# Merged and respread loads, and a second tile started earlier, in a decoder layer with routed experts

### What is the reference?

```python
# x: 32 x 64 x 128 float32; D = 128
def attn(q, k, v):                      # 512 fixed keys and values
    scale = q[:, ::16].reshape(32, 512) # one scale per key, from x itself
    s = einsum('bsd,btd->bst', q, k) * scale[:, None, :]
    return einsum('bst,btv->bsv', softmax(s), v)
x = layernorm(x + attn(x, k, v))
# 16 heads of 8, RoPE on q and k, mask, keys and values from ctx
x = layernorm(x + xattn(x, ctx, ctx, mask, Wq, Wk, Wv, Wo, bo))
# top-1 of 8 experts, hidden 512, relu
x = layernorm(x + ffn(x, router_W, router_b, W1, b1, W2, b2))
```

### What does the change do?

The four loads of a tile become two, each with a semaphore of its own (x transposed; x and scale in one array). The weights of the projections come in one load and the two biases in another. Keys, x transposed and values stay on SyncE's queue; tile 0's x and scale and the identity matrix go on ScalarE's. The other constants are loaded after the weights. Experts are loaded one to a slot in slots 2 to 9, and the pages blanked by 23 stores, eight to a slot, in slots 8 to 10. The scores of tile 1 and their scaling are issued in slot 0, and its transposition and the copy of it ahead of tile 0's x1. Memsets of VectorE's set-up go ahead of the pipeline, and one warm-up product at the start goes away.

```diff
@@ SyncE
-                load(xt[a.place][:, :], x_t[:, bass.ts(a.index, P)], x_in[a.place])
-                load(xk[a.place][:, :], x_tok[bass.ts(a.index, P), :], x_in[a.place])
-                for n in range(2):
-                    load(scale_bc[a.place][n * S:(n + 1) * S, :],
-                         x_scale[bass.ds(a.index * 2 + n, 1), :].to_broadcast([S, T]), x_in[a.place])
+                load(xt[a.place][:, :], x_t[:, bass.ts(a.index, P)], xt_in[a.place])
+                load(xs_in_sb[a.place][:, :], x_and_scale[bass.ts(a.index, P), :], x_in[a.place])
...
-                    if isinstance(a.index, int) and a.index == 0:
-                        for dst, src in ((w_qk[:, 0, :], wq), (w_qk[:, 1, :], wk), (w_qk[:, 2, :], wq_swap),
...
-                            load(dst, src, proj_in)
-                    if isinstance(a.index, int) and 2 <= a.index < STAGES:
-                        for e in range(2 * (a.index - 2), 2 * (a.index - 1)):
-                            load_expert(e)
-                if a and a.index == STAGES + 1:
-                    sp.wait_ge(blank_ready, 1)
-                    sp.dma_start(pages.rearrange("(j p) c -> p j c", p=P),
-                                 spread(blank[:, :], 1, [P, FT, ROW])).then_inc(blanked, 16)
+                    if a.index == 0:
+                        load(w_sb[:, :], weights, proj_in)
+                        load(bias_bc[:, :], biases.to_broadcast([P, D + E]), proj_in)
+                        load(cst[:, C_COS:], consts[:, C_COS:], consts_in)
+                    if 2 <= a.index < 2 + E:
+                        load_expert(a.index - 2)
+                    for j in range(FT):
+                        if a.index == STAGES + 2 + j // 8:
+                            sp.wait_ge(blank_ready, 1)
+                            sp.dma_start(pages[j * P:(j + 1) * P, :], blank[:, :]).then_inc(blanked, 16)

             load(kt_sb[:, :], attn_kt, keys_in)
-            load_first(Tile(0, 0))
-            load(ident, consts[:, C_ID:C_ID + P], consts_in)
-            load(v_sb[:, :, :], attn_v, consts_in)
-            load(cst[:, C_COS:], consts[:, C_COS:], consts_in)
+            load(xt[0][:, :], x_t[:, 0:P], xt_in[0])
+            load(v_sb[:, :, :], attn_v, values_in)
             pipeline(slot)
@@ TensorE
+            def transpose_p(a):
+                if a.index == 0:
+                    pe.wait_ge(ident_in, 16)
+                pe.wait_ge(p_ready, a.done)
+                wait_before(pe, r1_ready, a)
...
+                for t in range(TB):
+                    mm = nc.tensor.transpose(ps_pt[:, t * P:(t + 1) * P], p_sb[:, t * P:(t + 1) * P], ident)
+                mm.then_inc(pt_ready, 1)
+
+            def keys_scores(a):
+                pe.wait_ge(xt_in[a.place], a.landed)
+                wait_before(pe, s_scaled, a)
+                nc.tensor.matmul(ps_s[:, :], xt[a.place][:, :], kt_sb[:, :], start=True,
+                                 stop=True).then_inc(s_ready, 1)
...
-                if a:
-                    pe.wait_ge(x_in[a.place], (a.group + 1) * 64)
-                    wait_before(pe, s_scaled, a)
-                    nc.tensor.matmul(ps_s[:, :], xt[a.place][:, :], kt_sb[:, :], start=True,
-                                     stop=True).then_inc(s_ready, 1)
-                    if isinstance(a.index, int) and a.index < 2:
-
-                        keep_warm(1, ps_bt[:, 0:BANK])
+                if a and a.index != 1:
+                    keys_scores(a)
+                if a and a.index == 0:
+                    keep_warm(1, ps_bt[:, 0:BANK])
+                    keys_scores(Tile(0, 1))
+                if a and a.index == 1:
+                    keep_warm(1, ps_bt[:, 0:BANK])
...
+                if a and a.index == 1:
+                    transpose_p(a)
                 if p:
                     pe.wait_ge(x1_ready, p.done)
                     nc.tensor.transpose(ps_x1t, x1[p.place][:, :], ident).then_inc(x1t_ready, 1)
...
-            keep_warm(2, ps_bt[:, 0:BANK])
+            keep_warm(1, ps_bt[:, 0:BANK])
             pe.wait_ge(keys_in, 16)
@@ ScalarE
+                if a and a.index == 1:
+                    copy_p(a)
                 if p:
                     act.wait_ge(x1t_ready, p.done)
...
+            act.dma_start(xs_in_sb[0][:, :], x_and_scale[0:P, :]).then_inc(x_in[0], 16)
+            act.dma_start(ident, consts[:, C_ID:C_ID + P]).then_inc(ident_in, 16)
             act.wait_ge(pool_setup, 2)
@@ VectorE
-                for n in range(2):
-                    cp = nc.vector.memset(vz[n][:, :, :], 0.0)
-                cp.then_inc(setup_done, 1)
...
-                if a:
+                if a and a.index != 1:
                     scale_scores(a)
...
-                if a:
+                if a and a.index != 1:
                     negate_max(a)
+                if a and a.index == 0:
+                    scale_scores(Tile(0, 1))
+                    negate_max(Tile(0, 1))
...
             nc.vector.memset(idle_sb[:, :], 0.0).then_inc(idle_set, 1)
+            for n in range(2):
+                cp = nc.vector.memset(vz[n][:, :, :], 0.0)
+            cp.then_inc(setup_done, 1)
@@ GpSimd
-                            pool.wait_ge(blanked, 16)
+                            pool.wait_ge(blanked, FT * 16)
```

More of the change, by code:

```diff
@@ L86, in spread, with decoder_kernel @@
     return ap.unsqueeze(axis).to_broadcast(shape)
-def decoder_kernel(nc, x_tok, x_t, x_scale, ctx_t, mask, attn_kt, attn_v, wq, wq_swap, wk, wk_swap, wv, wo, bo,
-                   router_w, router_b, w1, b1, w2, b2, consts, out):
+def decoder_kernel(nc, x_t, x_and_scale, ctx_t, mask, attn_kt, attn_v, weights, biases, w1, b1, w2, b2, consts, out):
     with ExitStack() as ctx:
@@ L109, in decoder_kernel @@
         v_sb = sb("v_sb", [P, TB, D])
[L110 to L115, removed]
+        w_sb = sb("w_sb", [P, 6 * D + E])
+        w_qk = w_sb[:, 0:4 * D].rearrange("p (n c) -> p n c", n=4)
+        w_v = w_sb[:, 4 * D:5 * D].rearrange("p (n c) -> p n c", n=2)
+        w_o = w_sb[:, 5 * D:6 * D]
+        r_w = w_sb[:, 6 * D:]
+        bias_bc = sb("bias_bc", [P, D + E])
+        bo_bc = bias_bc[:, 0:D]
+        r_b = bias_bc[:, D:]
         xt = [sb(f"xt{n}", [P, P]) for n in range(2)]
-        xk = [sb(f"xk{n}", [P, D]) for n in range(2)]
-        scale_bc = [sb(f"scale_bc{n}", [P, T]) for n in range(2)]
+        xs_in_sb = [sb(f"x_and_scale{n}", [P, D + T]) for n in range(2)]
+        xk = [both[:, 0:D] for both in xs_in_sb]
+        scale_bc = [both[:, D:] for both in xs_in_sb]
         s_sb = sb("s_sb", [P, T])
@@ L269, in decoder_kernel @@
         out_stored = [sem(f"out_stored{n}") for n in range(RING)]
+        xt_in = [sem(f"xt_in{n}") for n in range(2)]
         x_in = [sem(f"x_in{n}") for n in range(2)]
+        ident_in = sem("ident_in")
+        values_in = sem("values_in")
         ctx_in = [sem(f"ctx_in{n}") for n in range(2)]
@@ L393, in _ @@
                 sp.dma_start(xs[j][:, :], pages[j * P:(j + 1) * P, :]).then_inc(xs_in[j], 16)
-        CONSTS = 3 * 16
-        PROJ = 9 * 16
+        CONSTS = 16
+        PROJ = 2 * 16
         WEIGHTS = E * 4 * 16
@@ L455, in transpose_scores @@
                         mm.then_inc(bt_ready, 1)
+            def transpose_p(a):
[3 more added lines that the diff above has]
+                wait_before(pe, r1_ready, a)
+                if a.index == BATCHES[0][1] + STAGES - 1:
+                    pe.wait_ge(rank_copied, 1)
+                for t in range(TB):
[6 more added lines that the diff above has]
+                                 stop=True).then_inc(s_ready, 1)
             def slot(a, p, q, r, w, c):
@@ L527, in slot @@
                     pe.wait_ge(ao_ready, w.done)
-                    nc.tensor.matmul(ps_wo(w), ao[:, :], w_o[:, :], start=True, stop=True).then_inc(wo_ready, 1)
-                if a:
[L530 to L538, removed]
+                    nc.tensor.matmul(ps_wo(w), ao[:, :], w_o, start=True, stop=True).then_inc(wo_ready, 1)
+                if a and a.index != 1:
+                    transpose_p(a)
                 if p:
@@ L552, in slot @@
                         wait_before(pe, log_copied, c)
-                    nc.tensor.matmul(ps_log, x2t[:, :], r_w[:, :], start=True, stop=True).then_inc(log_ready, 1)
+                    nc.tensor.matmul(ps_log, x2t[:, :], r_w, start=True, stop=True).then_inc(log_ready, 1)
                 if r and q:
@@ L556, in slot @@
                 if a:
+                    if a.index == 0:
+                        pe.wait_ge(values_in, 16)
                     pe.wait_ge(pt_copied, a.done)
@@ L635, in _, with copy_p @@
         def _(act):
+            def copy_p(a):
+                act.wait_ge(pt_ready, a.done)
+                wait_before(act, o_ready, a)
+                nc.scalar.copy(pt_sb[:, :], ps_pt[:, :]).then_inc(pt_copied, 1)
             def copy_rank(b):
@@ L684, in slot @@
```

(43 more changed lines are left out.)

### What does the profiler show before the change?

The page is one execution under the profiler, slowest core; times in us unless marked ns, Lnnn a source line. Parts: engine busy times, 40 slices in busy tenths (PEclk is TensorE's granted clock), DMA queues, the critical chain, the costliest instruction groups (busy, mean ns, idle before and its releaser), DMA issues. The chain is left out here.

```text
span 235.0 us, 6711 instructions
## 1 busy us (share of the span) xinstructions
PE 202.2 (86%) x2209; PEld 149.4 (64%) x2209; DVE 173.7 (74%) x558; ACT 120.3 (51%) x360; POOL 89.7 (38%) x161
## 2 busy tenths in 40 slices
PE   6898899999999999999995999892297999999940
PEld 1364478568667568668664686471144999999930
DVE  0176697897888697888968998886631699999960
ACT  2224455455465355465382553560404688888720
POOL 1024432343252243252243563656450044455551
PEclk9999999999999999999997999996569899999995
DMA  4832777774399211211211010000114521111000
GB/s 140 257 105 68 194 217 216 216 202 127 82 202 151 70 40 61 87 46 41 85 53 39 20 42 0 27 25 23 35 34 101 119 57 33 34 36 32 31 17 0
DMA packets 25809, 19.79 MB, mean 84 GB/s; under 512 B 6679, under 2 KB 20764, under 8 KB 25776
## 3 DMA queue, kind: packets, MB, share of 16 engines
q1 hardware_dynamic: 24528, 17.25, 28.8%
q0 software_dynamic: 1248, 2.12, 2.8%
HBM read 15.70 MB, written 4.10 MB: 84 GB/s over the span
## 5 line engine op out<-in xcount | busy, mean ns | idle before, releaser
L1127 POOL DMA_INDIRECT out<-res,xs x23 | 22.4, 972 | 32.4 <-DVE res L1044 30.9
L1059 POOL TENSOR_SCALAR ve<-mv 128x1 f32<-128x1 f32 x32 | 6.2, 194 | 67.0 <-DVE mv L821 38.6
L803 DVE TENSOR_REDUCE sc_max<-ps_sc 128x16 f32<-128x1024 f32 x16 | 19.6, 1223 | 13.6 <-PE ps_sc L413 13.6
L667 ACT ACTIVATE p_sb<-s_sb,s_nmax 128x512 f32<-128x512 f32 x16 | 11.5, 721 | 31.7 <-DVE s_nmax L780 31.7
L709 ACT ACTIVATE kbd<-qkt,cst 128x128 f32<-128x128 f32 x64 | 20.4, 389 | 9.3 <-POOL qkt L1107 9.2
L613 PE MATMUL ps_sc<-w_sb,ht_sb 128*128 x184 | 25.0, 280 | 0.2 <-issue 0.2
L413 PE MATMUL ps_sc<-kbd,qkt 32*64 32x256 f32 x256 | 21.1, 398 | 4.1 <-ACT kbd L709 2.1
L613 PEld LDWEIGHTS ps_sc<-w_sb,ht_sb 128*128 128x128 f32 x184 | 23.1, 197 | 0.4 <-issue 0.4
L696 ACT ACTIVATE pbt<-ps_bt 128x512 f32<-128x512 f32 x32 | 17.4, 595 | 8.4 <-PE ps_bt L451 8.4
L1009 DVE TENSOR_SCALAR ht_sb<-ps_bt,near 128x128 f32<-128x128 f32 x46 | 13.9, 344 | 9.7 <-PE ps_bt L602 8.6
L466 PE MATMUL ps_s<-kt_sb,xt 128*128 128x512 f32 x32 | 18.6, 665 | 1.7 <-DMA scale_bc<-in_x_scale 1.7
(11 more groups left out here) (169 smaller groups left out, 483.1 us busy)
## 6 DMA issues: line engine op xcount, KB each, us to landing
scale_bc<-in_x_scale SPq DMA_DIRECT2D x32, 128.0 KB, 3.1
near_sb<-in_w SPq DMA_DIRECT2D x8, 256.0 KB, 3.2
w_sb<-in_w SPq DMA_DIRECT2D x8, 256.0 KB, 4.1
pages<-blank SPq DMA_DIRECT2D x1, 1495.0 KB, 12.0
xs<-pages SPq DMA_DIRECT2D x23, 65.0 KB, 2.1
xt<-in_x_t SPq DMA_DIRECT2D x16, 64.0 KB, 2.2
xk<-in_x_tok SPq DMA_DIRECT2D x16, 64.0 KB, 2.6
ct<-in_ctx_t SPq DMA_DIRECT2D x16, 64.0 KB, 1.9
```

The lines of the kernel that those rows point to most:

```text
L803: nc.vector.tensor_reduce(sc_max[:, :], ps_sc[:, :].rearrange("p (h k) -> p h k", k=S), AX.X, ALU.max).then_inc(scmax_ready, 1)
L1127: pool.indirect_dma_start(out, bass.IndirectOffsetOnAxis(xs[done.index][:, D:D + 1].bitcast(U32), 0), res[done.place][:, :], None, bounds_ ...
```

### How fast was the old version?

| | |
|---|---|
| time, median of 3 | 237.88 us (237.64 to 238.15) |
| the profiled execution's own time | 236.82 us |
| its span | 235.0 us |
| TensorE matmul, busy | 202.2 us (86%) |
| VectorE, busy | 173.7 us (74%) |
| ScalarE, busy | 120.3 us (51%) |
| GpSimd, busy | 89.7 us (38%) |
| DMA | 19.79 MB, 25,809 packets, mean 84 GB/s |

### What was predicted before the run?

TensorE was taken to bound the kernel from the third slot to the experts; 237.88 us less 0.7 for the head and 0.9 for the blanks' stall gave 236.3 us, range 235.3 to 237.4.

### What happened to the run time?

The edit saved 1.0% of the run time.

The changed kernel takes 234.54 us (median of 9 runs, 233.82 to 236.13), beside 237.64 us for the kernel before in the same comparison: ratio 0.990, 95% interval 0.9856 to 0.9944, so 1.3 to 3.4 us less. The forecast was 1.6 us less and 236.3 us, with 235.3 as the low end. Slow executions are left out of the ratios, and of the counts by granted clock further down; so one kernel (blanks and experts) is given by two executions of six, as the other four were 4 to 5 us longer at a granted clock of 0.92 to 0.93.

The account below looks back on a forecast made before the run.

Parts of the forecast that it names:

- the merged loads save queue time that bounds nothing: Load queue: merging a tile's loads was said to save queue time without shortening the kernel; no gain was counted.
- The blanks: Mid-pipeline: storing blanks in 65 KB pieces drops TensorE's 0.93 us stall for the scale at 76.74 us; 0.9 us gained.
- The head: Start of the kernel: first transposition 0.3 us earlier, and 0.4 us from set-up moved ahead of RoPE; 0.7 us gained.
- The memsets: Head: 1.51 us of VectorE set-up ahead of the RoPE product moves to the idle start; 0.4 us gained.
- Spread experts: Middle: spreading the expert weights over more slots removes no wait; no gain was counted.
- The slow side that was named: Blanks and expert weights in the same slots hold up tile loads of three slots by 0.93 us each; 239.1 us, slower 0.07.

Follow-up runs that it names:

- blanks and experts: Kernel before with blanks in 23 stores in slots 8 to 10 and one expert to a slot in slots 2 to 9; 237.4 us beside 237.16 us.

### Why was the prediction right in sign and too small?

**The main cause is the load queue, in two parts: the blanks in pieces, and the merged loads of a tile.** The blanks in 23 stores alone took the kernel before to 236.65 us (ratio 0.9957, 1.0 us). Merging a tile's four loads into two as well took it to 234.65 us (ratio 0.9871, 0.9817 to 0.9925), the time of the whole change, 234.54 and 234.66 us in two comparisons. So the merging is worth about 2.0 us by the medians, though the interval of each ratio is some 2 us wide or more.

**The step that failed: "the merged loads save queue time that bounds nothing".** The forecast put this term at nothing; it measured about 2.0 us. It was read from one trace, in which TensorE waited 0.26 us for the last small weight load of the head, the router's bias. That load was issued at 11.89 us, behind 22 others at some 0.48 us each on one queue. With merged tile loads and split blanks it was issued at 9.95 us, the first projections started at 13.21 instead of 14.55 us, and the first head scores at 18.88 instead of 19.80 us. The wait of 0.26 us hid the rest, as the work ahead of it was late as well. Other traces of kernels with unmerged loads waited 1.25 and 1.72 us for the same load, 0.95 us for a tile load in slot 4, and 2.54 us in slot 11 with the blanks and experts in the same slots; five traces of kernels with merged loads and split blanks show none of these waits. Whether the fewer issues or the fewer, longer rows bring a tile in sooner was not separated. The Trainium skill (DMA: Bandwidth & Descriptors, Rules for kernel authors) says of two transfers to halves of the partitions to use one over all 128; the traces agree as far as the queue's time goes: the issue of the two halves of the scale took 1.11 to 2.04 us, that of the merged load 0.43 us in all tiles but one.

**Where the gain lies in the changed kernel is shown in part.** In its two traces slot 12 starts 1.1 and 1.2 us earlier than in the trace of the kernel before, of which 0.93 us are the stall. The medians differ by 3.1 us in one comparison. The traced execution of the kernel before was 0.8 us quicker than its median, and the stalls of its other executions were not traced.

**The granted clock is a part that the forecast did not have.** The profiled pair differs by 0.8 us behind slot 12, where the experts start: there the kernel before held a stretch at the lower level (0.67 and 0.76 over 6 us) and the changed kernel none. Single traces show such a stretch with merged loads as well. But the mean granted clock of an execution was 0.95 or more in 3 of 44 executions of the kernel before and in 19 of 33 executions of the four kernels with split blanks and merged loads. At a like clock these are 2.1 to 2.4 us faster than the kernel before, of 2.9 us between the medians of the two groups; some 0.5 to 0.8 us come with the clock. How the loads act on it stays open.

**The blanks: right in place, and in size as far as the noise allows.** Forecast 0.9 us for the stall of 0.93 us behind a store of 1,495 KB; measured 1.0 us with that edit alone (0.1 to 1.9 us), and no wait at the scores of tile 9.

**The head: the second step that failed, 0.7 us forecast and 0.05 us in the trace.** The forecast had the first tile's transposition between 0.2 us later and 0.9 us earlier, at best guess 0.3 earlier, from a sum of TensorE's products. It left out that the first scores still wait for a load: TensorE stood idle 1.64 us for x transposed, so the warm-up product that went away gained nothing. In the profiled run the transposition came 0.41 us later, 10.31 instead of 9.90, as the second tile's scores in front of it took 1.78 us at the slow rate; freed set-up and late transposition cancel. With the second tile's work back in its old place behind that transposition, and the loads as changed, the transposition came at 9.14 and the head scores at 18.60 us, 1.0 us earlier than with the new order in one run; the time was 234.04 us, within the interval of the changed kernel. So the new order gained nothing that can be seen in the time, and in the trace it cost. The memsets, forecast at 0.4 us, are worth about 0.3: in two kernels the queries of the first tile start at 14.92 us, and the head scores behind them at 18.60 us with the memsets moved and at 18.88 without.

**Spread experts: right that they remove no wait.** The changed kernel with two experts to a slot again took 234.77 us.

**The slow side that was named exists, but not in this kernel.** Blanks and experts in the same slots cost TensorE a wait of 2.54 us where the tile loads were not merged. The changed kernel with the single store back took 244.87 us: the next tile's load took 4.99 us to issue, TensorE waited 4.13 us, and that slot took 13.78 instead of 8.54 us at a granted clock of 0.58. The edits depend on each other; the sum of single terms left that out.

### What carries over to other kernels?

Count the issues on a load queue as work: at half a microsecond each, 23 loads set here when the last one landed, and the wait showed under the name of a small bias. Where a load is just in time in one trace (a wait of 0.2 us), ask what other runs show before calling its queue free, and read the time of every run beside its granted clock before a late difference is called chance. Try edits to one queue together and in pairs, since a large store and the loads beside it share one order.

### What did the runs show of the hardware that was not expected?

- The same scores of 128x512 took 1.02, 1.13, 1.63 or 1.78 us as the second tile's in four runs of the same head; with starts at 8.46 to 8.76 us, the transposition behind them came at 9.32 to 10.31 us. The granted clock's column reads 1.00 in these stretches even where a product took twice its later time, so the durations have to be read there. The Trainium skill (TensorE: Matmul & The Clock Gate, Part 1) says that the number of slow matmuls at a kernel's start varies from run to run; these four traces agree.
- After a wait of 2.04 us for the constants the granted clock fell to 0.53 in one kernel (12 to 14 us); after one of 1.86 us at the same place it stayed at 1.00 in another:

```profile
8.00:10.00 2.00, 0.00 (x0) 1.00 1.13 250
10.00:12.00 2.00, 1.30 (x9) 1.00 0.95 190
12.00:14.00 2.00, 2.00 (x7) 0.53 0.25 53
14.00:16.00 2.00, 2.00 (x6) 0.61 0.37 113
```

The fence shows the first of the two by stretch: TensorE's busy time is 0.00 ahead, and the lower level comes some 2 us after work resumed.

- The issue of one small load on SyncE's queue took 0.33 us where the queue was free and 4.99 us behind 578 KB of weights and a store of 1,495 KB.
